# NaN test from row statistics, and batches 0 and 1 projected inside layer 1's attention

## The chip, the cores and the metric

One NeuronCore of a Trainium2 chip runs the whole program. The metric is the device time of one execution in microseconds (us). The engines are called PE (TensorE), DVE (VectorE), ACT (ScalarE), POOL (GpSimd) and SP (SyncE, which here only issues DMAs). They run their own instruction lists and meet at semaphores.

## The reference, cut to what matters

Two layers work on x of 4 batches x 512 tokens x 128 features (f32). Each layer has a cross attention to 32 context rows of 96 features, added to x, and then a mixture of 8 experts of which each token uses two, added too. In layer 1 the attention has 16 heads of 8 features:

```python
attn = jnp.einsum('bhqd,bhkd->bhqk', q, k) * scale
attn = jnp.clip(attn, -CLAMP, CLAMP)          # CLAMP = 10000
attn = jax.nn.softmax(attn, axis=-1)
attn = jnp.where(jnp.any(jnp.isnan(attn)), jnp.asarray(1.0 / Nkv, attn.dtype), attn)
x = jnp.einsum('bhqk,bhkd->bqhd', attn, v).reshape(B, Nq, Cq)
return x @ Wo + bo
```

So one NaN anywhere in the softmax of layer 1 turns all of its weights into 1/32. Its queries come from x normalised over the features (mean and variance of each row). The experts' router in layer 1 reads x after the attention, normalised again: silu(z @ rw1 + rb1) @ rw2 + rb2, of which the two largest logits choose the experts and their gates.

## The kernel before, in words

The order of work is written out by hand: each engine has one list of calls, and semaphores tie them together. There is no planner. A tile is 128 tokens; a batch b has 4 tiles t, and tile n = 4b + t runs from 0 to 15.

Stages in order of time: set-up and layer 0's attention and routing; layer 0's feed-forward `ffn(0)` over 39 tiles of routed rows; preparation of layer 1's keys (`prepare1`), in which x takes in what the experts gave back (`add_back`), batch by batch; layer 1's attention (`attention1`, one function of this name on each engine); behind it the router of layer 1; `ffn(1)`; the last additions and the stores.

Folded keys: PE multiplies the widened keys of a batch with the query weights, and ACT copies the result to `key_heads` (`copy_key_heads`). Scores of a tile are then one matmul (f32, two passes) of the normalised and transposed rows `zT_a` with `key_heads`.

The loop of `attention1` for tile n:
- PE: `scores1(n + 2)` into one of three banks (SCORES), `weigh(n - 1)` (8 small matmuls with the values and a column of ones), at the first tile of a batch `turn_a1` (four transposes of the next batch's z_a), in some iterations warm-ups (matmuls on zeros, `nothing`, L508), `turn_probs1(n)` (four transposes, L737), and at n = 6, 10, 14 `turn_att1` of the batch before.
- DVE: the maximum of each head (L1527), its clip (L1528, 128x16), the clip and subtraction over the 128x512 scores (L1532, called the main clip), which releases POOL; then `divide(n - 3)`. In the first tiles it also adds what came back for batches 2 and 3 and takes their statistics.
- POOL: `cap_shift(n)` (L451), a minimum with 0 over 128x512, then ACT may go on. POOL also makes the powers for rstd (`power_a`) and z_a of batches 1 to 3 (`normalise_a`, L460), batch 1's ahead of the loop, and sums what the experts gave back for batches 1 to 3 (`sum_back0`, L446).
- ACT: `find_nan(n)` (L1021), a tanh over the raw scores whose sum over the row goes to `nan_seen`, so that a NaN in any score survives in the sum; `copy_pT(n - 1)` (L1026), the exponential of tile n (L1046), `copy_zT1`, `copy_attT`.

At the end of the loop PE sums `nan_seen` over all partitions with a matmul with ones (L779) into bank 3, and DVE's `guard_against_nan` makes of it `guard_b` (which switches the row of the even-weights output on) and `keep_bits` (an all-ones or all-zero mask). `keep_att1(b)` (L1567) ands the turned attention of batch b with that mask in place. `output1(b)` projects: two bf16 matmuls with the even-weights rows (L798, L800) and 8 with Wo (L804). `add_attention1(b)` (L1252 to L1259) adds the output to x and takes mean and variance.

The router follows, batch by batch, all of it behind the loop: `power_r1` on POOL, batch 0's rows normalised by DVE (`normalise_first1`) and copied by ACT (`copy_rows1`), the others by DVE's `shift_rows1` and ACT's `normalise_rows`; `turn_r` (PE, L615), `copy_zT` (ACT), `hidden1` (PE, L630), `silu1` (ACT), `logits1` (PE, L623), `pick` (DVE, L1304 to L1318, finds the two best experts), `rank` (PE, L640 to L643, counts how many rows went to each expert ahead of these), `place` (DVE, L1336 to L1348) and `gate_rows` (L1368), and then POOL's `scatter_rows`, 8 indirect DMAs for each batch. The groups are batch 0, batch 1, and batches 2 and 3 together. `map_part` works out which expert each feed-forward tile has. SP loads the routed rows of tiles 0 to 4 and 5 to 12 when the first 6 and the first 10 tiles of tokens are scattered, and tiles 13 to 38 when all are.

## Time and profile before

| what | us |
|---|---|
| median of 3 runs | 333.37 (329.92 to 333.89) |
| the profiled execution | 333.04 |
| its span, first to last instruction | 331.3 |
| mean granted clock of TensorE | 0.942 of full speed |
| PE busy | 286.3 (86%) |
| DVE busy | 244.9 (74%) |
| ACT busy | 170.8 (52%) |
| POOL busy | 205.1 (62%) |

The profiled execution's own time is 1.74 us longer than its span. Times in the rows below count from the start of the span. A duration is that of one instruction, or of several merged ones where the row has an x2, x4 or the like. "DVE name L1532" is an instruction of DVE that writes the named tile and was issued by line 1532. A granted clock of 1.00 is 2.4 GHz and one of 0.50 is 1.2 GHz.

### The profile page before, as it was taken

The numbers are of one execution on the slowest core, as the hardware profiler recorded it, in microseconds if no ns is written. First come the engines' busy times: TensorE is split into PE (matmuls) and PEld (weight loads), VectorE is DVE, ScalarE is ACT, GpSimd is POOL, SyncE is SP. The second block draws the span as 40 slices with busy tenths as digits, with TensorE's granted clock in tenths as the row PEclk, the third lists the DMA queues.
The fourth block names the chain that finished last, engine by engine and source line by source line (L and its number), as shares of the span: only waits on it lengthen the run. The fifth ranks groups of instructions, "written<-read, shape, count | busy, mean of one in ns | idle before, by whom it ended". The sixth has DMA issues, their size and how long they took to land.

```text
span 331.3 us, 7662 instructions
## 1 busy us (share of the span) xinstructions
PE 286.3 (86%) x2070; PEld 232.3 (70%) x2070; DVE 244.9 (74%) x782; ACT 170.8 (52%) x388; POOL 205.1 (62%) x216
## 2 busy tenths in 40 slices
PE   8965968999999999875999998978799999999910
PEld 5831527999999997332667776544499999999900
DVE  3878984877777775978588869685788777777636
ACT  4305353677767774524367763651055656666600
POOL 2373777777775556479877532177777777756520
PEclk9997595999999999999699999997999999999985
DMA  5892124433432010599000000011334343310137
GB/s 165 279 296 61 49 66 110 110 106 106 108 103 68 26 40 14 172 382 272 0 2 1 2 1 0 2 42 49 100 108 116 99 106 98 96 43 27 36 107 273
DMA packets 30420, 31.82 MB, mean 96 GB/s; under 512 B 5814, under 2 KB 21140, under 8 KB 30380
## 3 DMA queue, kind: packets, MB, share of 16 engines
q1 hardware_dynamic: 23676, 20.10, 22.1%
q0 software_dynamic: 4544, 8.54, 7.8%
q10 hardware_dynamic: 2160, 2.69, 2.4%
q8 instruction: 19, 0.31, 0.4%
q14 instruction: 21, 0.17, 0.2%
HBM read 20.52 MB, written 11.70 MB: 97 GB/s over the span
## 4 chain that ended last, share of the span: by engine, by line
PE 63%; DVE 21%; ACT 5%; POOL 3%; issue 3%; DMA 3%; DVEq 1%; ACTq 0%; POOLq 0%
PE bank L686 21%; PE bank L698 20%; PE bank L748 4%; PE bank L508 4%; PE bank L731 3%; PE bank L676 2%; PE bank L737 2%; ACT row L951 2%; DMA back<-contrib 2%; PE bank L630 1%; DVE even_row L1222 1%; POOL z_a L460 1%; DVE hid L1461 1%; DVE bn_r L1240 1%; PE bank L623 1%
## 5 line engine op out<-in xcount | busy, mean ns | idle before, releaser
L427 POOL DMA_INDIRECT contrib<-y_out,xs x78 | 80.9, 1038 | 40.8 <-ACT y_out L998 29.8
L698 PE MATMUL bank<-w,hid 128*128 x624 | 84.1, 278 | 2.3 <-ACT hid L993 2.2
L686 PE MATMUL bank<-xT,staged 128*128 128x128 f32 x624 | 84.5, 280 | 1.8 <-DVE staged L1451 1.5
L439 POOL DMA_INDIRECT sent<-row,slot x64 | 63.3, 989 | 29.7 <-issue 17.9
L698 PEld LDWEIGHTS bank<-w,hid 128*128 128x128 f32 x624 | 76.7, 194 | 3.7 <-issue 3.6
L686 PEld LDWEIGHTS bank<-xT,staged 128*128 128x128 f32 x624 | 77.5, 195 | 2.5 <-issue 1.9
L1461 DVE TENSOR_TENSOR hid<-bank,staged 128x512 f32<-128x512 f32 x78 | 53.9, 691 | 29.7 <-PE bank L686 28.9
L993 ACT ACTIVATE hid<-hid 128x512 f32<-128x512 f32 x78 | 49.2, 630 | 41.6 <-DVE hid L1461 40.2
L508 PE MATMUL bank<-nothing 128*128 128x512 bf16 x198 | 54.8, 422 | 1.2 <-DVE nothing L1134 1.1
L1451 DVE COPY staged<-table 128x646 f32 (+1 forms) x78 | 41.1, 527 | 8.9 <-issue 3.9
L998 ACT ACTIVATE y_out<-y_raw,xs 128x128 f32<-128x128 f32 x78 | 31.3, 401 | 16.9 <-DVE y_raw L1471 11.8
L508 PEld LDWEIGHTS bank<-nothing 128*128 128x128 bf16 x198 | 20.4, 108 | 24.9 <-issue 9.9
L451 POOL TENSOR_SCALAR sc<-sc 128x512 f32<-128x512 f32 x16 | 23.8, 1487 | 10.1 <-DVE sc L1532 10.0
L1471 DVE TENSOR_TENSOR y_raw<-bank,staged 128x128 f32<-128x128 f32 x78 | 22.0, 282 | 4.5 <-PE bank L698 4.5
L676 PE MATMUL bank<-ident,xs 128*128 128x128 f32 x78 | 21.7, 278 | 3.0 <-DMA xs<-sent 3.0
L748 PEld LDWEIGHTS bank<-v_head,pT 128*128 128x128 f32 x128 | 17.1, 205 | 10.0 <-ACT pT L1026 9.0
L951 ACT ACTIVATE row<-x_sb,shift_r,rstd_r 128x256 f32<-128x256 f32 x28 | 14.5, 587 | 11.2 <-DVE shift_r L1269 11.2
L984 ACT ACTIVATE xT<-bank,staged 128x128 f32<-128x128 f32 x39 | 17.2, 442 | 3.6 <-DVE staged L1451 3.6
L748 PE MATMUL bank<-v_head,pT 128*128 128x36 f32 x128 | 17.9, 289 | 0.6 <-ACT pT L1026 0.5
L1527 DVE TENSOR_REDUCE max_all<-bank 128x16 f32<-128x512 f32 x16 | 11.0, 687 | 9.2 <-PE bank L731 9.1
L731 PE MATMUL bank<-y_out,zT_a 128*128 128x512 f32 x32 | 17.3, 634 | 0.3 <-ACT zT_a L931 0.3
L361 POOL TENSOR_TENSOR rstd<-var_eps,minus_half 128x4 f32<-128x4 f32 (+1 forms) x7 | 8.2, 1169 | 13.2 <-DVE var_eps L1124 11.0
(250 smaller groups left out, 364.4 us busy)
## 6 DMA issues: line engine op xcount, KB each, us to landing
xs<-sent SPq DMA_DIRECT2D x78, 66.0 KB, 1.9
table<-in_L_ffn_fc_w SPq DMA_DIRECT2D x1, 2048.0 KB, 8.9
back<-contrib SPq DMA_DIRECT2D x8, 256.0 KB, 4.7
back<-contrib ACTq DMA_DIRECT2D x8, 256.0 KB, 5.3
table<-in_L_ffn_we SPq DMA_DIRECT2D x1, 2048.0 KB, 11.5
contrib<-y_out,xs POOLq DMA_INDIRECT x78
sent<-pad_tile SPq DMA_DIRECT2D x18, 66.0 KB
sent<-row,slot POOLq DMA_INDIRECT x64, 2.3
```

The lines of the kernel that those rows point to most:

```text
L427: pool.indirect_dma_start(out=contrib[l], out_offset=bass.IndirectOffsetOnAxis(ap=xs[:, j, AT_DEST:AT_DEST + 1].bitcast(I32), axis=0), in_ ...
L439: pool.indirect_dma_start(out=sent[l], out_offset=bass.IndirectOffsetOnAxis(ap=slot[:, k, TB * b + t:TB * b + t + 1], axis=0), in_=row[:, ...
L508: mm(dst[:, :].rearrange("p (o q) -> p o q", o=4), nothing[:, :], nothing[:, :].unsqueeze(1).broadcast_to([P, 4, P]), start=True, stop=True)
L676: nc.tensor.transpose(bank[j % 2][:, 0:P], xs[:, j, 0:D], ident[:, :]).then_inc(sem("x_turned"), 1)
L686: m = mm(bank[2 + h][:, P * f:P * (f + 1)], staged[:, j % STAGED, P * f:P * (f + 1)], xT[:, h, :], start=True, stop=True)
L698: m = mm(bank[4 + h][:, 0:D], hid[:, h, P * f:P * (f + 1)], w2[:, one(e), f, :].rearrange("p o d -> p (o d)"), start=(f == 0), stop=(f == ...
L731: mm(bank[SCORES[n % 3]][:, :], zT_a[:, b % 2, P * t:P * (t + 1)], key_heads[:, b, :], start=True, stop=True).then_inc(sem("scores_done1"), 1)
L748: m = mm(bank[WEIGHED[n % 2]][:, w * c:w * (c + 1)], pT[:, n % 2, P * c:P * (c + 1)], v_head[:, n // TB, GROUP * c:GROUP * (c + 1), :].rea ...
L993: s.activation(hid[:, j % 2, :], hid[:, j % 2, :], func).then_inc(sem("hid_ready"), 1)
L998: s.activation(y_out[:, j, :], y_raw[:, j % 2, :], ACT.Copy, scale=xs[:, j, AT_GATE:AT_GATE + 1]).then_inc(sem("y_gated"), 1)
L1451: v.tensor_copy(staged[:, j % STAGED, 0:W_TABLE[l]], table[:, one(e), 0:W_TABLE[l]].rearrange("p o f -> p (o f)"))\
L1461: v.tensor_tensor(hid[:, h, :].rearrange("p (f q) -> p f q", f=FC), bank[2 + h][:, :].rearrange("p (f q) -> p f q", f=FC), staged[:, j % S ...
```

## The change

The NaN test no longer reads the scores. `nan_mark` has 16 columns for the row statistics of the tiles (mean - mean + rstd, made by DVE's `mark_rows` in tile 7) and 4 for the folded keys: the copies to `key_heads` become activations that also leave their row sum there. `find_nan` is gone, the scores have two banks instead of three, and PE takes the sum over partitions in tile 8, where DVE's guard follows.

POOL no longer normalises z_a for batches 1 to 3: DVE makes a shift (-mean x rstd, `shift_a1`) and ACT the rows (`normalise_a`). The keep of batches 0 and 1, their projections `output1(0)` and `output1(1)`, their additions with statistics, and batch 0's power, shift, rows (`normalise_rows(1, 0)`), `turn_r(0)` and `hidden1(0)` move into the loop. `turn_att1(2)` moves from n = 14 to n = 15. The order behind the loop changes: `output1(3)`, `turn_r(1)` and `hidden1(1)` now stand ahead of `rank(1, 0)` on PE, and on DVE `shift_rows1(2)` stands behind `gate_rows(1, 0)`. `normalise_first1`, `copy_rows1`, POOL's `normalise_a` and `z_r` are removed. The core of the diff:

```diff
@@ -232,9 +232,11 @@
...
-        SCORES = (2, 3, 6)
+        SCORES = (2, 3)
+        TURNED_R = (6, 5, 5, 5)
+        HIDDEN = (6, 0, 0, 0)
...
-        PROJECTED = (4, 3, 1, 4)
+        PROJECTED = (6, 0, 3, 4)
@@ -450,33 +452,20 @@
...
-            def normalise_a(b, t0, t1):
-
-                pool.wait_ge(sem("rstd_ready_a"), 3 + b + 1)
-                if t0 == 0:
-                    pool.wait_ge(sem("z_turned_a"), b)
-                for t in range(t0, t1):
-                    n = TB * b + t
-                    m = g.tensor_scalar(z_a[:, t, :], x_sb[:, n, :], mv[:, n, 0:1], rstd[:, n:n + 1], ALU.subtract, ALU.mult)
-                if t1 == TB:
-                    m.then_inc(sem("z_ready_a"), 1)
-
...
-                normalise_a(1, 0, TB)
-                sum_back0(3)
...
+                    if n == 0:
+                        sum_back0(3)
...
-                    if b < 2 and t == 2:
-                        normalise_a(b + 2, 0, 2)
-                    if b < 2 and t == 3:
-                        normalise_a(b + 2, 2, TB)
+                    if n == 11:
+                        power_r1(0)
@@ -607,12 +596,9 @@
...
-                if b == 0:
-                    pe.wait_ge(sem("z_ready_r"), 1)
-                else:
-                    pe.wait_ge(sem("rows_copied"), nth(1, b))
+                pe.wait_ge(sem("rows_copied"), nth(1, b))
...
-                    m = nc.tensor.transpose(bank[5][:, P * t:P * (t + 1)], z_r[:, t, :] if b == 0 else row[:, TB * b + t, 0, 0:D], ident[:, :])
+                    m = nc.tensor.transpose(bank[TURNED_R[b]][:, P * t:P * (t + 1)], row[:, TB * b + t, 0, 0:D], ident[:, :])
@@ -722,13 +708,13 @@
...
-                if n >= 3:
-                    pe.wait_ge(sem("nan_seen"), n - 2)
+                if n >= 2:
+                    pe.wait_ge(sem("clipped1"), n - 1)
...
-                mm(bank[SCORES[n % 3]][:, :], zT_a[:, b % 2, P * t:P * (t + 1)], key_heads[:, b, :],
+                mm(bank[SCORES[n % 2]][:, :], zT_a[:, b % 2, P * t:P * (t + 1)], key_heads[:, b, :],
@@ -755,6 +741,8 @@
...
+                if b == 2:
+                    pe.wait_ge(sem("var_ready_r"), nth(1, 1))
@@ -765,29 +753,32 @@
...
                 scores1(1)
-                scores1(2)
-                warm_up(5, bank[7])
+                warm_up(8, bank[7])
                 for n in range(NT):
                     b, t = divmod(n, TB)
-                    if 1 <= n and n + 2 < NT:
+                    if n + 2 < NT:
                         scores1(n + 2)
-                    if n >= NT - 2:
-                        pe.wait_ge(sem("nan_seen"), n)
-                        warm_up(3, bank[SCORES[(n - 1) % 3]])
-                    if n == NT - 1:
-                        pe.wait_ge(sem("nan_seen"), NT)
-                        mm(bank[3][:, 0:NT], ones_f[:, :], nan_seen[:, :], start=True, stop=True).then_inc(sem("nan_summed"), 1)
+                    if n == 8:
+                        pe.wait_ge(sem("rows_marked"), 1)
+                        mm(bank[6][:, 0:NT + BATCHES], ones_f[:, :], nan_mark[:, :], start=True, stop=True).then_inc(sem("nan_summed"), 1)
+                    if n == 9:
+                        output1(0)
+                    if n == 13:
+                        output1(1)
+                    if n == 14:
+                        turn_r(0)
+                    if n == 15:
+                        pe.wait_ge(sem("router_loaded1"), 16 * 3)
+                        hidden1(0)
                     if n >= 1:
...
                         turn_a1(b + 1)
-                    if 1 <= n < 5:
+                    if 1 <= n < 5 or n >= NT - 2:
                         warm_up(3, bank[4 + n % 2])
                     turn_probs1(n)
-                    if t == 2 and b >= 1:
-                        turn_att1(b - 1)
-                warm_up(3, bank[SCORES[(NT - 2) % 3]])
-                output1(0)
+                    if n in (6, 10, 15):
+                        turn_att1((6, 10, 15).index(n))
                 weigh(NT - 1)
@@ -822,23 +813,19 @@
...
-            pe.wait_ge(sem("router_loaded1"), 16 * 3)
...
-            output1(1)
+            warm_up(2, idle)
+            output1(2)
...
-            output1(2)
...
-            turn_r(0)
+            logits1(0)
...
-            hidden1(0)
-            warm_up(3, idle)
-            logits1(0)
-            warm_up(9, idle)
+            output1(3)
...
-            warm_up(2, idle)
+            warm_up(4, idle)
+            hidden1(1)
...
-            hidden1(1)
-            output1(3)
+            warm_up(4, idle)
@@ -932,7 +919,17 @@
...
-                s.copy(key_heads[:, b, :], bank[2 + b][:, :]).then_inc(sem("key_heads_ready"), 1)
+                s.activation(key_heads[:, b, :], bank[2 + b][:, :], ACT.Identity, accum_out=nan_mark[:, NT + b:NT + b + 1])\
+                    .then_inc(sem("key_heads_ready"), 1)
+
+            def normalise_a(b):
+
+                act.wait_ge(sem("shift_ready_a"), b)
+                act.wait_ge(sem("z_turned_a"), b)
+                for t in range(TB):
+                    n = TB * b + t
+                    m = s.activation(z_a[:, t, :], x_sb[:, n, :], ACT.Identity, bias=shift_a[:, n:n + 1], scale=rstd[:, n:n + 1])
+                m.then_inc(sem("z_ready_a"), 1)
@@ -945,23 +942,16 @@
...
-                act.wait_ge(sem("shift_ready_r"), b // 2 + 1 if l == 0 else PAIRS + b)
+                act.wait_ge(sem("shift_ready_r"), b // 2 + 1 if l == 0 else PAIRS + b + 1)
...
-            def copy_rows1():
-
-                act.wait_ge(sem("z_ready_r"), 1)
-                for t in range(TB):
-                    m = s.copy(row[:, t, :, 0:D], z_r[:, t:t + 1, :].broadcast_to([P, TOP, D]))
-                m.then_inc(sem("rows_copied"), 1)
-
...
-                s.activation(hidT[:, :], bank[0][:, :], ACT.Silu, bias=col[:, R_RB1:R_RB1 + 1]).then_inc(sem("router_silu"), 1)
+                s.activation(hidT[:, :], bank[HIDDEN[b]][:, :], ACT.Silu, bias=col[:, R_RB1:R_RB1 + 1]).then_inc(sem("router_silu"), 1)
@@ -1037,19 +1019,24 @@
...
                 copy_zT1(0)
+                normalise_a(1)
                 for n in range(NT):
                     b, t = divmod(n, TB)
-                    find_nan(n)
                     if n >= 1:
...
                         copy_zT1(b + 1)
-                    if t == 3 and b >= 1:
-                        copy_attT(b - 1)
+                    if n in (3, 7):
+                        normalise_a(2 + n // TB)
+                    if n in (7, 11, 15):
+                        copy_attT((7, 11, 15).index(n))
+                    if n == 12:
+                        normalise_rows(1, 0)
+                    if n == 14:
+                        copy_zT("r", 0, zT_r, bank[TURNED_R[0]])
                 copy_pT(NT - 1)
-                copy_attT(BATCHES - 1)
             widen_bq()
@@ -1077,12 +1064,11 @@
...
-            copy_zT("r", 0, zT_r, bank[5])
...
-            copy_rows1()
+            copy_attT(BATCHES - 1)
...
+            copy_zT("r", 1, zT_r, bank[5])
...
-            copy_zT("r", 1, zT_r, bank[5])
@@ -1522,7 +1501,9 @@
...
-                    scores = bank[SCORES[h]][:, :].rearrange("p (h k) -> p h k", k=KEYS)
+                    scores = bank[SCORES[n % 2]][:, :].rearrange("p (h k) -> p h k", k=KEYS)
+                    if n == 0:
+                        shift_a1(1)
@@ -1532,6 +1513,10 @@
...
+                    if n in (3, 7):
+                        shift_a1(2 + n // TB)
+                    if n == 7:
+                        mark_rows()
@@ -1539,10 +1524,30 @@
...
                         gather_a(b + 2)
-                guard_against_nan()
-                keep_att1(0)
+                    if n == 8:
+                        guard_against_nan()
+                        keep_att1(0)
+                    if n == 10:
+                        add_attention1(0)
+                    if n == 12:
+                        shift_rows1(0)
+                        keep_att1(1)
+                    if n == 14:
+                        add_attention1(1)
                 divide(NT - 3)
                 divide(NT - 2)
+
+            def shift_a1(b):
+
+                dve.wait_ge(sem("rstd_ready_a"), 3 + b + 1)
+                mine = slice(TB * b, TB * (b + 1))
+                v.scalar_tensor_tensor(out=shift_a[:, mine], in0=mv[:, mine, 0], scalar=-1.0, in1=rstd[:, mine], op0=ALU.mult, op1=ALU.mult)\
+                    .then_inc(sem("shift_ready_a"), 1)
+
+            def mark_rows():
+
+                then_wait(v.tensor_tensor(nan_mark[:, 0:NT], mv[:, :, 0], mv[:, :, 0], ALU.subtract))
+                v.tensor_tensor(nan_mark[:, 0:NT], nan_mark[:, 0:NT], rstd[:, :], ALU.add).then_inc(sem("rows_marked"), 1)
             def divide(n):
@@ -1556,7 +1561,7 @@
...
-                then_wait(v.tensor_reduce(nan_sum[:, :], bank[3][:, 0:NT], AX.X, ALU.add))
+                then_wait(v.tensor_reduce(nan_sum[:, :], bank[6][:, 0:NT + BATCHES], AX.X, ALU.add))
@@ -1616,19 +1621,15 @@
...
-            keep_att1(1)
-            add_attention1(0)
+            keep_att1(2)
...
-            keep_att1(2)
-            normalise_first1()
-            add_attention1(1)
+            shift_rows1(1)
...
-            shift_rows1(1)
...
-            shift_rows1(2)
...
+            shift_rows1(2)
```

## Rows read from the trace of the kernel before

**Rows 1.** Chain of waits, 145 to 160 us: start, length, engine and line.

```profile
148.01 3.59 POOL z_a L460 x4
151.60 1.23 POOL back L446
...
155.02 0.66 PE bank L737 x4
```

**Rows 2.** Timeline of DVE, its first clip in the tile loop.

```profile
148.87 0.69 DVE L1532 SCALAR_TENSOR_TENSOR sc<-bank,max_clip 128x512 f32<-128x512 f32 x1
```

**Rows 3.** Windows: length, busy PE, PEld, DVE, ACT, POOL, then PEclk, DMA, GB/s.

```profile
152.00:154.00 2.00, 0.31 (x3) 0.07 (x1) 1.93 (x8) 0.00 (x0) 2.00 (x2) 1.00 1.06 291
...
156.00:158.00 2.00, 2.00 (x9) 1.35 (x7) 1.10 (x3) 1.70 (x6) 2.00 (x2) 0.54 0.55 132
```

**Rows 4.** Timeline, 189 to 194 us, all engines: plain tiles 12 to 15.

```profile
189.18 0.69 DVE L1527 TENSOR_REDUCE max_all<-bank 128x16 f32<-128x512 f32 x1
...
189.87 0.63 PE L737 MATMUL bank<-ident,sc 128*128 128x128 f32 x4
...
190.29 0.69 DVE L1532 SCALAR_TENSOR_TENSOR sc<-bank,max_clip 128x512 f32<-128x512 f32 x1
...
191.20 1.06 PE L748 MATMUL bank<-v_head,pT 128*128 128x36 f32 x8
...
192.09 0.64 PE L737 MATMUL bank<-ident,sc 128*128 128x128 f32 x4
...
192.61 0.69 DVE L1532 SCALAR_TENSOR_TENSOR sc<-bank,max_clip 128x512 f32<-128x512 f32 x1
...
193.38 1.49 POOL L451 TENSOR_SCALAR sc<-sc 128x512 f32<-128x512 f32 x1 [0.84 <-DVE sc L1532]
```

**Rows 5.** Chain of waits, 204 to 235 us.

```profile
204.28 0.86 PE bank L508 x4
...
206.26 1.14 PE bank L630 x2
...
209.25 0.20 DVE logit L1304
...
212.14 0.09 DVE gap L1318
...
214.11 0.22 PE bank L798
...
215.47 0.70 DVE x_sb L1252
...
217.10 0.39 DVE mv_r L1257 x4
...
232.06 0.21 PE bank L640
...
232.62 0.22 DVE row_of L1338
...
234.11 0.18 DVE row L1368
```

**Rows 6.** Groups by line and form, 146 to 200 us: find_nan on ACT.

```profile
L1021 ACT ACTIVATE hid<-bank 128x512 bf16<-128x512 f32 x16 | 9.5, 594 | 2.9 <-DVE sc L1532 2.9
```

**Rows 7.** Timeline, 195.6 to 197 us: NaN sum's weight load, first keep.

```profile
195.66 0.41 PEld L779 LDWEIGHTS bank<-nan_seen,ones_f 128*128 128x128 f32 x2
...
196.92 0.69 DVE L1567 TENSOR_TENSOR back<-back,keep_bits 128x512 int32<-128x512 int32 x1
```

**Rows 8.** Timeline, 164 to 165 us: a POOL cap, DVE's addition of back.

```profile
164.16 1.49 POOL L451 TENSOR_SCALAR sc<-sc 128x512 f32<-128x512 f32 x1 [1.33 <-DVE sc L1532]
...
164.48 0.83 DVE L1504 TENSOR_TENSOR x_sb<-x_sb,back 128x512 f32<-128x512 f32 x1
```

**Rows 9.** SP timeline, load of tile 13; chain of waits, PE's tile 12.

```profile
259.76 0.36 SPq L328 DMA_DIRECT2D xs<-sent  x1
...
262.78 0.89 PE bank L686 x8
```

More of the change, by code:

```diff
@@ L161, in build @@
         shift_r = sb("shift_r", [P, BATCHES, TB])
-        z_r = sb("z_r", [P, TB, D])
         zT_r = sb("zT_r", [P, SEQ])
@@ L205, in build @@
         hid = sb("hid", [P, 2, F])
-        nan_junk = hid[:, 0, :].bitcast(BF16).rearrange("p (n k) -> p n k", n=2)
         y_raw = sb("y_raw", [P, 2, D])
@@ L212, in build @@
         max_clip = sb("max_clip", [P, NT, HEADS])
-        nan_seen = sb("nan_seen", [P, NT])
+        nan_mark = sb("nan_mark", [P, NT + BATCHES])
+        shift_a = sb("shift_a", [P, NT])
         nan_sum = sb("nan_sum", [P, 1])
@@ L488, in _ @@
             attention1()
-            for b in range(3):
+            for b in range(1, 3):
                 power_r1(b)
@@ L629, in hidden1 @@
                 pe.wait_ge(sem("zT_copied_r"), b + 1)
-                mm(bank[0][:, :], rw1[:, :], zT_r[:, :], start=True, stop=True).then_inc(sem("router_hidden"), 1)
+                mm(bank[HIDDEN[b]][:, :], rw1[:, :], zT_r[:, :], start=True, stop=True).then_inc(sem("router_hidden"), 1)
             def rank(l, i):
@@ L1014, in load_back @@
                     act.dma_start(back[:, b, 1, :, :], src.rearrange("(p t) d -> p t d", p=P)).then_inc(sem(f"back_{b}"), 16)
-            def find_nan(n):
-                act.wait_ge(sem("clipped1"), n + 1)
-                if n >= 2:
-                    act.wait_ge(sem("nan_seen"), n - 1)
-                s.activation(nan_junk[:, n % 2, :], bank[SCORES[n % 3]][:, :], ACT.Tanh, accum_out=nan_seen[:, n:n + 1])\
-                    .then_inc(sem("nan_seen"), 1)
             def copy_pT(n):
@@ L1270, in shift_rows0 @@
                                        op0=ALU.mult, op1=ALU.mult).then_inc(sem("shift_ready_r"), 1)
-            def normalise_first1():
-                dve.wait_ge(sem("rstd_ready_r"), 2 + 1)
-                for t in range(TB):
-                    m = v.tensor_scalar(z_r[:, t, :], x_sb[:, t, :], mv_r[:, 0, t, 0:1], rstd_r[:, 0, 0, t:t + 1], ALU.subtract, ALU.mult)
-                m.then_inc(sem("z_ready_r"), 1)
             def shift_rows1(b):
```

## The prediction

> **What bounds the kernel now.** I read the page's shares and slices first: PE is busy 86% of the span and nearly full in both feed-forward stages, while layer 1's attention and routing lie between them. The change touches only that middle, so I then read the chain of waits from there on, and beside it the timeline. The loop over 16 tiles opens late: POOL spends 3.59 us on batch 1's z_a and 1.23 us on a sum, though DVE's first clipped tile is out at 148.87 + 0.69; the cap runs only behind them (at 151.60 + 1.23 = 152.83) and PE's first turn of probabilities comes at 155.02 [rows 1, 2]. PE, nearly idle meanwhile, then works at half clock: 0.31 us busy in 152 to 154, granted clock 0.54 in 156 to 158 [rows 3]. From the fifth tile on the chain lies on PE. A plain tile is 2.22 us of PE (turn to turn) and 2.32 us on DVE (clip to clip, a short wait for POOL's cap inside) [rows 4]: the two engines are almost equally full, so DVE work put into this loop is not free. Behind the loop the chain runs through DVE, ACT and PE in turn: pick of batch 0 at 209.25, output of batch 3 at 214.11, its addition at 215.47 [rows 5]. From there to the next stage the change alters no order, so one number decides: when DVE starts batch 3's addition.
>
> **Part 1, the opening.** POOL no longer makes z_a, and its second sum goes behind the first cap. The cap follows a clip's start by 0.77 and PE's turn follows the cap by 2.19, 2.96 together [rows 1, 4]. So turn 0 can start at 148.87 + 2.96 = 151.8, 3.2 us early. ACT makes batch 1's z_a in four passes once DVE has given the shift, ahead of the first clip; a whole 128x512 pass there is 0.59 us [rows 6], so I put the four at 0.6 to 2.4 us and take 1.5: ready before turn 0, no wait. Tile 1: the sum now ends at 149.64 + 1.49 + 1.23 = 152.4; before, DVE's small clip of the maxima came out only with that sum's end, so I put its main clip at 152.5 and turn 1 at 155.5. The key copies gain an accumulator: I bound it by 0 and by find_nan's whole 0.59 each, 2.4 us for four, beside DVE's work on batch 0. ACT waits for that work afterwards: nothing. The banks go from three to two, and scores now wait for the clip two tiles back, which DVE has done by then: nothing, while PE is the bound.
>
> **Part 2, tiles 1 to 7.** With 8 warm-ups ahead instead of 5 and a shorter gap I expect full clock here. PE: 6 x 2.22, three rounds of three warm-ups (4 take 0.86 [rows 5], so 3 x 0.65), and two extra sets of four transposes (0.47 each; weighing follows turning by 1.33, of which 0.86 are scores [rows 4]): 16.2 us, turn 7 at 171.7. Removing find_nan takes 16 x 0.59 and its read-outs off ACT, which was no bound, and makes room for z_a, batch 0's rows and copies: counted at nothing. Without that room three z_a at 1.5 and batch 0's rows, about 6 us, would stand on ACT between copies that PE waits for. POOL's power for batch 0's rows stands behind cap 11 and ahead of cap 12, about 1 us; POOL is busy 1.49 of each 2.32 and takes it while DVE does the keep of tile 12: nothing. The matmul of the NaN sum waits for marks that DVE makes in tile 7; scores, weighing and turning stand behind it on PE, but DVE is then a tile ahead: nothing.
>
> **Part 3, the guard and what follows.** The NaN sum is at PE at 171.7 + 1.33 = 173.0 and, by the old distance from its weight load to the first keep (1.26 [rows 7]), that keep starts at 174.3; DVE idles some 1.5 us for it. This is the first loss. Then 0.69 for the keep, and 1.11 from a reduce to its clip [rows 4, 7]: clip 9 at 176.1. DVE is now the bound, for up to clip 15 it has 6 x 2.32 = 13.9, two additions with statistics (215.47 to 217.49, and a variance: 2.2 each, 4.4 [rows 5]), a keep 0.69 and shifts 0.2: 19.2 us, clip 15 at 195.3. Before, it was at 192.61 [rows 4]. So the lead of the opening has become a lag of 2.7 us, for some 7 us of DVE work moved forward. PE's two outputs (1.36 each, 214.11 to 215.47), turn_r and hidden lie beside that DVE work. Scores 11 to 15 wait for clips there.
>
> One more price belongs here. DVE's keep and the marks have two SBUF inputs, and POOL's caps run beside them: a full block could cost each most of one cap, 1.49 [rows 4], together up to 2.5 us. The nearest row is DVE's addition of `back` at 164.48, also two SBUF inputs, begun while POOL's cap ran (164.16 to 165.65): 0.83 us, so no full block [rows 8]; against the 0.69 of the keep that is 0.1 more, which I leave out. The Trainium skill (SBUF — State Buffer, Who interferes with whom) says that a DVE instruction with two SBUF inputs contends with a GpSimd instruction that reads SBUF. By it the sum would be 2.5 us higher; the row speaks against it here. It stays a small rival.
>
> **Part 4, behind the loop.** Turn 15 starts at 195.3 + 2.96 = 198.3. The third turning of attention (0.47) and its copy on ACT (0.6) now stand ahead of the last copy of probabilities, then 1.33 as before: weighing at 200.7. Weighing 0.89, two warm-ups 0.43, output 1.36, addition 2.2 and handovers 0.1: 205.7 is the pick of batch 0, 3.5 us before the old 209.25. Logits of batch 0 are ready by 205.5 (output end, turning 0.47, warm-ups 0.86, logits about 1.1). That z_a, projections and hidden units for batch 0 are earlier is thus worth those 3.5 us.
>
> But the order behind the pick is longer. Place now waits for a rank that stands on PE behind output 3, turn_r 1, four warm-ups and hidden 1; output 3 waits for a keep behind the pick. From the pick: 2.98, keep 0.69, output 1.36, turn 0.47, warm-ups 0.86, hidden 1.14, rank 0.56 [rows 5], then place and gate. For twice the tiles those take 234.29 - 232.62 = 1.67; I take 1.4. Sum 9.46: batch 3's addition at 215.1, 0.4 us before the old 215.47. The old distance was 6.2.
>
> PE has nothing to do from about 207 until the keep at 209.4. The only two-way bound for its clock is full and half. Half doubles hidden 1 and part of the rank: 0 to 1.8 us. The gap resembles that of 152 to 154 [rows 3], so I take 0.9.
>
> The scatters start with that gate and so about 1 us later than before; the first load that needs all of them goes out at 259.76 and PE works on the tile ahead of it at 262.78 [rows 9]. Both move later by nearly the same, so nothing is added. SP's and POOL's queues are otherwise passed by nothing.
>
> **Sum.** -0.4 + 0.9 = +0.5 us. The profiled execution took 333.04 (331.3 and 1.74 around it), near the median 333.37. So 333.5 us: no change, the measurement of this kernel telling apart about 2%.
>
> **The rivals.**
> A, the lead survives. If DVE finds the guard's sum ready (1.5 us) and the inserted work fills waits it already has (a wait inside each 2.32), the pick is at 203.4 and full clock holds: 333.0 - 0.4 - 2.3 = 330.3 us. For it: DVE waited for scores in the old loop. Against: those waits lie mostly in the half-clock tiles.
> B, slower: PE at half clock in the loop. In tiles 9 to 13 PE waits for clips, nearly 1 us a tile. If the clock falls to half over three tiles, each takes 4.4 us of PE (2 x 2.22) where DVE's work, spread evenly, takes 19.2 / 6 = 3.2: 3 x 1.2 = 3.6, 337.1 us. It decides once PE at half clock needs more than DVE, that is from the first such tile. Against: PE has work for over two thirds of that stretch, while it was nearly idle before the old fall. The Trainium skill (TensorE: Matmul & The Clock Gate, What's actually happening) has the gate depend on how busy PE has recently been; the half-clock rows agree.
> C, keep and marks blocked by caps: 333.5 + 2.5 = 336.0 us, with rows 8 against it.
>
> **How the numbers follow.** Forecast 0.55, A 0.25, B 0.12, C 0.08. The range of 329.5 to 338.0 us reaches a little past A and B. Over 2% faster (below 326.7) would need the whole lead and more: 0.05. Over 2% slower (above 340): 0.04. Within: 0.91.
>
> **What would show it.** Right: first turn of probabilities near 152; clock 1.0 from 154 on; DVE waiting for the NaN sum; clip 15 near 195, later than 192.61; pick near 206; rank over 4 us behind the pick's end; addition of batch 3 near 215. Wrong: clip 15 before 192.6, half clock in the loop, a keep of over 1 us, or a wait for rows at the feed-forward's 14th tile.

## The result, and the profile after

The changed kernel takes 335.52 us, median of 12 runs (333.12 to 337.36), against 333.37 (329.62 to 339.51) for 12 runs of the kernel before beside them: ratio 1.0084, 95% interval 1.0052 to 1.0115. That is 2 to 3 us slower, small but resolved; within the 2% called no change. The profiled execution has a span of 333.5 us (331.3 before).

The page after: busy shares, slices and the chain.

```profile
span 333.5 us, 7616 instructions
...
PE 285.6 (86%) x2066; PEld 232.7 (70%) x2066; DVE 246.1 (74%) x784; ACT 168.1 (50%) x372; POOL 193.3 (58%) x204
...
PEclk9997599999999999899999999699789999999975
...
PE 55%; DVE 16%; POOL 9%; DMA 7%; issue 6%; SPq 3%; ACT 3%; ACTq 1%; DVEq 0%; POOLq 0%
```

The line to stop at is the last: POOL holds 9% of the chain that ended last, where it held 3% before. Something of POOL's now sets the end.

The opening, DVE, ACT and POOL beside PE (timeline after; these rows answer to [rows 1, 2]):

```profile
147.33 1.27 POOL L448 TENSOR_TENSOR back<-back 128x512 f32<-128x512 f32 x1
...
147.40 1.22 DVE L1544 SCALAR_TENSOR_TENSOR shift_a<-mv,rstd 128x4 f32<-128x4 f32 x1 [1.11 <-POOL rstd L363]
...
148.65 1.65 ACT L931 ACTIVATE z_a<-x_sb,shift_a,rstd 128x128 f32<-128x128 f32 x4 [1.37 <-DVE shift_a L1544]
...
149.46 0.69 DVE L1513 SCALAR_TENSOR_TENSOR sc<-bank,max_clip 128x512 f32<-128x512 f32 x1
...
150.25 1.86 POOL L453 TENSOR_SCALAR sc<-sc 128x512 f32<-128x512 f32 x1 [1.65 <-DVE sc L1513]
...
152.82 0.66 PE L723 MATMUL bank<-ident,sc 128*128 128x128 f32 x4 [0.48 <-ACT sc L1028]
```

z_a takes 1.65 us on ACT instead of 3.59 on POOL, the cap follows its clip at once, and PE's first turn comes at 152.82 instead of 155.02, although this execution is 0.59 us late at the first clip (149.46 for 148.87) for reasons ahead of the change. Then the clock (windows after, against [rows 3]):

```profile
154.00:206.00 52.00, 48.80 (x312) 35.45 (x312) 43.04 (x138) 30.04 (x57) 27.03 (x20) 1.00 0.08 20
206.00:208.00 2.00, 0.00 (x0) 0.00 (x0) 1.73 (x11) 0.00 (x0) 0.20 (x1) 0.89 0.00 0
208.00:210.00 2.00, 1.36 (x6) 1.36 (x7) 0.70 (x2) 0.00 (x0) 0.00 (x0) 0.50 0.00 0
210.00:212.00 2.00, 2.00 (x10) 1.61 (x9) 0.00 (x0) 0.39 (x1) 0.00 (x0) 0.50 0.00 0
212.00:214.00 2.00, 2.00 (x6) 0.90 (x4) 0.00 (x0) 0.30 (x2) 0.00 (x0) 0.50 0.00 0
```

Full clock through the whole loop; half, 1.2 GHz, from 208 to past 214, after PE had nothing at all in 206 to 208. The guard and the rest of DVE's loop (timeline after, against [rows 4, 7]):

```profile
174.23 0.18 DVE L1564 TENSOR_REDUCE nan_sum<-bank 128x1 f32<-128x20 f32 x1 [2.12 <-PE bank L763]
...
174.95 0.69 DVE L1572 TENSOR_TENSOR back<-back,keep_bits 128x512 int32<-128x512 int32 x1
...
176.49 0.69 DVE L1513 SCALAR_TENSOR_TENSOR sc<-bank,max_clip 128x512 f32<-128x512 f32 x1
...
194.72 0.69 DVE L1513 SCALAR_TENSOR_TENSOR sc<-bank,max_clip 128x512 f32<-128x512 f32 x1
```

DVE stood 2.12 us for the NaN sum, and its clip 15 came at 194.72, later than the old 192.61 in spite of the early opening. The chain of waits behind the loop (start, length, engine and line), against [rows 5]:

```profile
205.03 0.20 DVE logit L1283
...
207.99 0.61 DVE back L1572
208.64 2.08 PE bank L795 x8
210.72 0.85 PE bank L601 x4
211.57 1.71 PE bank L497 x4
213.28 1.48 PE bank L616 x2
...
218.54 0.94 POOL sent L441
...
231.01 0.98 POOL sent L441
231.99 0.30 issue
232.29 2.27 DMA sent<-row,slot
...
237.64 3.38 DMA xs<-sent
241.07 0.47 PE bank L662
```

Read it downwards: pick of batch 0, the keep of batch 3, output 3 (2.08 us where it took 0.91), turning, warm-ups, hidden 1, then place and gate, four rows on ACT, and from there scatter behind scatter on POOL until the twelfth, whose rows PE waits for. Before, the chain went past the scatters, from place of the last batch over DVE's tile table to its staging of the first tile's weights (chain before):

```profile
232.62 0.22 DVE row_of L1338
...
238.15 0.56 DVE staged L1451
...
238.85 1.14 PE bank L686 x8
```

Three rows after the change carry the loss: place, whose wait of 6.30 was spent on what the order had put ahead of its rank, the addition of batch 3 (before: 215.47 [rows 5]), and the first scatter (before: 215.15).

```profile
215.01 0.19 DVE L1317 TENSOR_TENSOR row_of<-bank,region_at 128x32 f32<-128x32 f32 x1 [6.30 <-PE bank L629]
...
216.25 0.68 DVE L1238 TENSOR_TENSOR x_sb<-x_sb,bank 128x512 f32<-128x512 f32 x1
...
217.11 1.10 POOL L441 DMA_INDIRECT sent<-row,slot  x1 [10.91 <-DVE row L1347]
```

### The profile page after: what moved, and what is told of

The parts are those of the page before. It is cut to its first block, busy times and chain, and to the rows that moved or that the text cites. A ratio compares the mean times of both kernels' runs of the same rounds, so it can differ in the third digit from the quotient of the medians.

```text
span 333.5 us, 7616 instructions
## 1 busy us (share of the span) xinstructions
PE 285.6 (86%) x2066; PEld 232.7 (70%) x2066; DVE 246.1 (74%) x784; ACT 168.1 (50%) x372; POOL 193.3 (58%) x204
## 4 chain that ended last, share of the span: by engine, by line
PE 55%; DVE 16%; POOL 9%; DMA 7%; issue 6%; SPq 3%; ACT 3%; ACTq 1%; DVEq 0%; POOLq 0%
PE bank L672 19%; PE bank L684 19%; POOL sent L441 6%; PE bank L734 3%; PE bank L497 3%; PE bank L717 2%; PE bank L662 2%; DMA back<-contrib 2%; DMA sent<-row,slot 2%; DMA xs<-sent 2%; PE bank L723 2%; DMA x_sb<-in_x 2%; SPq L327 1%; ACT row L948 1%; DVE even_row L1208 1%
## 5 line engine op out<-in xcount | busy, mean ns | idle before, releaser
L429 POOL DMA_INDIRECT contrib<-y_out,xs x78 | 78.6, 1008 | 44.1 <-ACT y_out L988 33.1
L497 PE MATMUL bank<-nothing 128*128 128x512 bf16 x194 | 53.0, 418 | 1.1 <-DVE nothing L1120 1.1
L1430 DVE COPY staged<-table 128x646 f32 (+1 forms) x78 | 42.6, 546 | 10.3 <-issue 5.8
L948 ACT ACTIVATE row<-x_sb,shift_r,rstd_r 128x256 f32<-128x256 f32 x32 | 16.5, 587 | 12.1 <-DVE shift_r L1255 11.2
L734 PEld LDWEIGHTS bank<-v_head,pT 128*128 128x128 f32 x128 | 15.7, 191 | 8.7 <-ACT pT L1008 7.5
L662 PEld LDWEIGHTS bank<-ident,xs 128*128 128x128 f32 x78 | 11.3, 145 | 9.4 <-issue 4.8
L734 PE MATMUL bank<-v_head,pT 128*128 128x36 f32 x128 | 16.6, 276 | 1.5 <-ACT pT L1008 1.4
```

What stands on the lines that cost most here:

```text
L429: pool.indirect_dma_start(out=contrib[l], out_offset=bass.IndirectOffsetOnAxis(ap=xs[:, j, AT_DEST:AT_DEST + 1].bitcast(I32), axis=0), in_ ...
L497: mm(dst[:, :].rearrange("p (o q) -> p o q", o=4), nothing[:, :], nothing[:, :].unsqueeze(1).broadcast_to([P, 4, P]), start=True, stop=True)
L662: nc.tensor.transpose(bank[j % 2][:, 0:P], xs[:, j, 0:D], ident[:, :]).then_inc(sem("x_turned"), 1)
L734: m = mm(bank[WEIGHED[n % 2]][:, w * c:w * (c + 1)], pT[:, n % 2, P * c:P * (c + 1)], v_head[:, n // TB, GROUP * c:GROUP * (c + 1), :].rea ...
L1430: v.tensor_copy(staged[:, j % STAGED, 0:W_TABLE[l]], table[:, one(e), 0:W_TABLE[l]].rearrange("p o f -> p (o f)"))\
```

## The experiments

Distances in the profiles are given from clip 0, from clip 15 or from the scatter, since clip 0 itself lies between 148.01 and 151.62 from one profile to the next. All ratios are against the kernel before, timed beside each experiment; the experiment has 12 runs or 6 (e5, e6, e10, e11). A profile shows one execution, which can lie a few us from the median: e3's took 328.25 us, e6's 334.21 and e10's 332.27, against medians of 330.89, 337.22 and 329.6. SCATTER below is the theory that layer 1's first scatter sets the end.

**e1_rank_first**: the changed kernel, rank(1, 0) ahead of output 3 on PE, and on ACT the ratio for batch 0's gates ahead of the copy of batch 1's turned rows, as before the change.

```diff
-            output1(3) ... turn_r(1), warm_up(4), hidden1(1)
-            rank(1, 0)
+            rank(1, 0)
+            output1(3) ... turn_r(1), warm_up(4), hidden1(1)
```

> The changed kernel with rank(1, 0) directly behind the logits of batch 0 on PE (ahead of output 3, turn_r 1 and hidden 1), and ACT's ratio of batch 0 ahead of its copy of batch 1's turned rows, as before the change. Theory ORDER (the loss is that place, gate and the first scatters of batch 0 wait for a rank queued behind output 3, turning, warm-ups and hidden 1 at half clock): place goes on some 6 us earlier, at about 209 instead of 215.0, the first scatter starts near 211 instead of 217.1, batch 3's addition near 211 instead of 216.25, the feed-forward no longer waits for its first rows, and the time falls by 3 to 5 us, to about 331.5 us (0.99 of before). Rival LOOP (the loss is the DVE work moved into the tile loop, clip 15 being 2 us late, and the order behind the loop costs nothing): the time stays at the changed kernel's 335.5 us.

331.71 us, 0.9991 (0.9954 to 1.0028), where 0.99 was expected: faster than the changed kernel, no faster than before. Pick to scatter fell from 12.08 to 5.81, yet the end came only 2.4 us sooner behind clip 15. Output 3 is still at half clock (1.92 us), and staging comes only 0.7 sooner. So the order is the loss, but past some point another path takes over.

**e2_warm_gap**: the changed kernel, PE kept busy over the gap.

```diff
-            warm_up(2, idle)
+            warm_up(18, idle)
             output1(3)
```

> The changed kernel with 18 warm-ups instead of 2 on PE ahead of output 3, so that PE isn't idle from 205.8 to 208.6. Theory CLOCK (a good part of the loss is the half clock from 207 to 215 that this idle stretch brings): granted clock 1.0 in 206 to 216, output 3 to rank in 4.4 us instead of 6.4, place about 2.3 us earlier, time 333.2 us. Theory ORDER alone expects the same sign, since the queue ahead of the rank gets shorter, and the queue's remaining 4 us still costing. Rival: the scatters are bound elsewhere and the time stays at 335.5 us.

333.75 us, 1.0061 (1.0033 to 1.0089). The clock is 1.00 from 204 to 212, and pick to scatter is 9.75 instead of 12.08: the half clock cost 2.3 us there, the order itself the other 3.9 of the 6.2 us by which that distance had grown (5.90 before). This split rests on the profiles; timed, the interval overlaps that of the changed kernel (1.0052 to 1.0115).

**e3_keep_early**: the changed kernel, DVE's keep of batch 3 ahead of the pick.

```diff
+            keep_att1(3)
             pick(1, 0)
-            keep_att1(3)
```

> The changed kernel with DVE's keep of batch 3 ahead of the pick of batch 0 instead of behind it; PE's order is as in the changed kernel. Output 3, turn_r 1 and hidden 1 then run beside the pick. Theory ORDER: pick 0.7 us later, but the rank is free when the pick ends, place near 209, no idle stretch of PE and no half clock there, time about 331.5 us, like the run with the rank first. Rival LOOP: 335.5 us or, for the later pick, 336 us.

330.89 us, 0.9970 (0.9934 to 1.0006). The pick is 0.6 later, scatter and end 5.6 sooner behind clip 15: output 3 fills PE's gap, no half clock up to 212, pick to scatter 5.89. One DVE operation of 0.69 us, one place earlier, is worth 1.1% against the changed kernel (0.9970 to 1.0084).

**e4_half_alone**: the kernel before with the opening's half of the change alone: marks and key accumulators in place of find_nan, z_a on ACT, POOL's sum behind the first cap. Nothing moves into the loop; guard, banks and PE's order stay.

> The kernel before with one half of the change alone: NaN test from row statistics and folded keys, z_a on ACT, POOL's second sum behind the first cap. Outputs, additions, batch 0's router input and the order behind the loop stay as before, with three banks of scores and the guard at the loop's end. Theory (the opening's lead of some 4 us is real and DVE then runs plain tiles at 2.32 us): clip 15 near 187.5 instead of 192.61, everything behind it earlier by about 5 us, time 328.5 us, ratio 0.985. Rival (the lead is eaten by the loop's own bound whatever moves into it): clip 15 at 192 and 333 us.

329.4 us, 0.9929 (0.9891 to 0.9968): faster, but by less than the 0.985 expected. Clip 15 is 38.19 us behind clip 0, against 43.74 before and 45.26 after, and starts at 188.80 (187.5 expected).

**e5_half_early**: e4, and behind the loop output 3 at once and its keep ahead of the pick.

```diff
-            warm_up(9, idle)
+            warm_up(2, idle)
+            output1(3)
+            warm_up(1, idle)
...
-            output1(3)
...
+            keep_att1(3)
             pick(1, 0)
-            keep_att1(3)
```

> The half-alone kernel with DVE's keep of batch 3 ahead of the pick of batch 0 and output 3 on PE directly behind the logits of batch 0 (two warm-ups ahead of it, one behind, in place of nine). Theory ORDER: nothing then stands between the gate of batch 0 and batch 3's addition, which comes about 1.1 us earlier against the first clip than in the half-alone kernel; the scatters start at the same distance. Time 0.5 to 1 us below the half-alone kernel, near 328.7 us, about 0.990 of before. Rival SCATTER (the 32 scatters and the loads behind them bound the feed-forward once its start comes over 4 us earlier): the time equals the half-alone kernel's.

328.23 us, 0.9858 (0.9818 to 0.9898): the lowest ratio of all, 1.4% under the kernel before, and 0.7% under e4, where 0.990 was expected and the rival had no difference from e4. The two intervals only just touch.

**e6_order_alone**: the kernel before, with nothing but PE's order behind the loop changed.

```diff
-            rank(1, 0)
             hidden1(1)
             output1(3)
+            rank(1, 0)
```

> The kernel before with only PE's order behind the loop changed: rank(1, 0) behind hidden 1 and output 3 instead of ahead of both. Nothing of the loop is touched. Theory ORDER: place of batch 0 waits until about 215.7 instead of 213.04 on the kernel before's scale, the scatters start 2.7 us later, batch 3's addition 1.5 us later, and the first rows are late for the feed-forward: 1.5 to 2.7 us slower, about 1.006. Rival LOOP: no difference, 1.000.

337.22 us, 1.0124 (1.0073 to 1.0176), twice the 0.6% expected. It is the cleanest run, for only PE's order differs. Behind clip 15 the first scatter comes 2.6 later (25.16 for 22.54), batch 3's addition 1.4 later, DVE's first staging not at all (45.55 for 45.54), and the end 3.4 later. Of scatter and staging only the scatter moved; PE's waits for rows in 226 to 300 grew from 0.5 to 3.1 us, and POOL holds 15% of the chain that ended last instead of 3%. The profile by itself doesn't show the loss from clip 0 on, since its loop ran 3.7 us faster at full clock; that comes from the timed ratio.

**e7_guard_late**: the changed kernel, guard and keep 0 in tile 9, output 0 in tile 10, addition of batch 0 in tile 11.

```diff
-                    if n == 8:
+                    if n == 9:
...
-                    if n == 10:
+                    if n == 11:
```

> The changed kernel with DVE's guard and first keep one tile later (tile 9), output 0 in tile 10 and its addition in tile 11; the NaN sum on PE stays in tile 8. Theory: DVE's wait of 2.1 us for the NaN sum goes away, since DVE clips tile 9 in that time, and clip 15 comes 1.5 to 2 us earlier against the first clip (43.3 instead of 45.3 us behind it); with the order behind the loop unchanged the time falls by as much, to 333.8 us. Rival (the wait only moved: DVE or PE waits for output 0 or the addition instead): clip 15 where it was, 335.5 us.

332.47 us, 0.9990 (0.9958 to 1.0023), 0.9% under the changed kernel. DVE finds the NaN sum ready, and clip 15 is 43.77 behind clip 0 instead of 45.26. From pick to scatter it is 10.70 instead of 12.08, too: the half clock ended earlier (0.72 granted in 210 to 212 and 1.00 in 212 to 214, for 0.50 in both). So 1.5 of the gain is the wait, and 1.4 is in the stretch behind the pick; why the clock came back sooner is open.

**e8_warm_ffn**: the changed kernel with 28 warm-ups instead of 18 ahead of the feed-forward.

> The changed kernel with 28 instead of 18 warm-ups ahead of the feed-forward, so that PE isn't idle from 235.8 to 237.5 while the late rows are awaited. Theory CLOCK: the half clock of the first tiles (a first up-projection of 1.91 instead of 1.13 us) goes, 1 to 1.5 us faster, 334.3 us. Theory ORDER (the rows' landing decides, the tiles behind it catch up anyway): the third tile's rows land at the same time, gain under 0.5 us.

335.57 us, 1.0080 (1.0048 to 1.0112): no change. The clock of 238 to 244 went from about 0.5 to 1.00, and still nothing was won, for PE waits for rows, at the second tile and then at the sixth:

```profile
239.08 0.33 PE L662 MATMUL bank<-ident,xs 128*128 128x128 f32 x1 [0.79 <-DMA xs<-sent]
...
248.99 0.33 PE L662 MATMUL bank<-ident,xs 128*128 128x128 f32 x1 [2.21 <-DMA xs<-sent]
```

Full clock put PE some 2 us ahead by the fourth tile (its rows turned at 242.83 instead of 244.75). The sixth tile opens the second group of loads; PE reached it at 248.72 without a wait in the changed kernel, and here its rows came at 248.99. Between the twelfth scatter's landing and that load SP was issuing the whole time: five loads and four writes of padding rows.

**e9_pool_delay** and **e11_pool_delay4**: the kernel before, POOL held up ahead of its first scatter by two or four more powers over values that nobody reads any more (the diff is e9's; e11 has `range(4)`).

```diff
+                if l == 1 and b == 0 and t0 == 0:
+                    for d in range(2):
+                        g.tensor_tensor(rstd_r[:, d, 1, :], var_r[:, d, 1, :], minus_half[:, 0:TB], ALU.pow)
```

> The kernel before with two extra powers (128x4, 1.0 us each, on values that nobody reads in layer 1) on POOL between the gate of batch 0 and the first scatter of layer 1. DVE, PE and ACT are untouched. Theory SCATTER (in all profiles but one the span ends 115.5 to 117.7 us behind layer 1's first scatter, so the queue of 32 scatters sets the end as soon as it starts later than in the kernel before; margin there about 0.5 to 1 us): the first scatter 2.1 us later, 1 to 2 us slower, about 1.005. Rival ADDITION (batch 3's addition and the chain through pick of batches 2 and 3 set the end, as the prediction had it): no difference, 1.000.

333.73 us, 1.0006 (0.9972 to 1.0039). SCATTER's 1.005 lies outside that interval, but it was meant for a scatter 2.1 later; the scatter came only 1.5 later, for POOL had idled a little there. Less the margin of 0.5 to 1 us, that leaves 0.5 to 1 us of loss, and the interval holds both that and none. Too little to tell.

> As the POOL-delay run, with four extra powers instead of two: the first scatter of layer 1 starts about 3.5 us later than in the kernel before (26 us behind clip 15 instead of 22.5), DVE, PE and ACT untouched. The run with two moved the first scatter by 1.5 us and showed 1.0006, from 0.9972 to 1.0039, which holds both theories. Theory SCATTER with a margin of 0.5 to 1 us in the kernel before: 2.5 to 3 us slower, 1.008 to 1.009. Rival ADDITION: 1.000.

337.0 us, 1.0103 (1.0047 to 1.0158).

```profile
214.15 3.93 POOL L439 TENSOR_TENSOR rstd_r<-var_r,minus_half 128x4 f32<-128x4 f32 x4 [5.11 <-DVE row L1371]
...
218.26 1.12 POOL L442 DMA_INDIRECT sent<-row,slot  x1 [0.18 <-issue]
```

The scatter is 3.4 later behind clip 15, batch 3's addition not at all (22.85 for 22.86), and the end 4.2 later. That the addition decides is thus refuted. The run doesn't part scatter from staging: POOL's power for batch 3 stood behind the delay too, and staging came 3.3 later. e6 does part them.

**e10_late_early**: e7 and e3 together.

> The whole change with both repairs: guard one tile later (as in the guard-late run) and the keep of batch 3 ahead of the pick of batch 0 (as in the keep-early run). Theory: the two gains add, since one is in the loop (1.5 us) and the other behind it (7 us at the first scatter); first scatter about 60 us behind the first clip, time equal to the half-early kernel's within 0.5%, about 0.987 of before. Rival: they overlap, and the time is that of the keep-early kernel, 0.997.

329.6 us, 0.9883 (0.9828 to 0.9939): the two gains add (0.9% and 1.1% against the changed kernel, together 2.0%).

**e12_loop_alone**: the changed loop, with the old order behind it. Beside PE's order, shown here, ACT's ratio for batch 0 stands again ahead of the copy of batch 1's turned rows, and DVE's `shift_rows1(2)` ahead of the keep of batch 3.

```diff
-            warm_up(2, idle)
-            output1(3)
+            warm_up(9, idle)
             turn_r(1)
-            warm_up(4, idle)
-            hidden1(1)
+            warm_up(2, idle)
             rank(1, 0)
-            warm_up(4, idle)
+            hidden1(1)
+            output1(3)
```

> The changed kernel's loop, with the order behind the loop on PE, ACT and DVE as in the kernel before as far as the moved calls allow: turn_r 1, rank of batch 0, hidden 1, output 3, and the shift of batch 2 ahead of the keep of batch 3. Theory ORDER: the first scatter comes about 6 us behind the pick of batch 0 as in the kernel before, instead of 12; the time falls by 3 to 4 us against the changed kernel and is that of the rank-first run or a little below, 0.995 to 0.999, and not below the half-alone kernel's 0.993, since the moves inside the loop bring nothing by themselves. Rival LOOP: 1.008 as the changed kernel.

330.93 us, 0.9953 (0.9915 to 0.9992), as expected. Its chain is the old one again, over place and DVE's table, with no scatter in it:

```profile
230.90 0.23 DVE row_of L1316
...
234.72 0.24 DVE first_f L1397
235.74 0.31 DVEq L1426
236.47 0.51 DVE staged L1429
237.11 1.14 PE bank L672 x8
```

All profiles side by side, in us: clip 15 from clip 0; then from clip 15 the first scatter, DVE's first staging of the feed-forward, and the end; last, pick of batch 0 to first scatter.

```
          c0..c15  scatter  staging     end  pick..scatter
before      43.74    22.54    45.54  138.69    5.90
after       45.26    22.39    42.81  138.78   12.08
e1          45.26    16.11    42.11  136.38    5.81
e2          45.26    20.06    43.69  137.08    9.75
e3          45.26    16.80    38.81  133.23    5.89
e4          38.19    22.52    45.96  140.20    5.87
e5          38.21    22.17    42.81  137.65    5.53
e6          40.02    25.16    45.55  142.06    8.53
e7          43.77    21.00    41.41  136.54   10.70
e8          45.25    22.43    42.85  139.14   12.12
e9          43.67    24.01    44.21  140.42    7.37
e10         43.78    16.80    38.48  135.10    5.89
e11         41.89    25.96    48.79  142.90    9.32
e12         45.25    16.18    40.83  133.76    5.87
```

The end is, to 1.1 us, the later of scatter + 116.4 and staging + 93.2, in 13 of the 14 (e10 is 1.9 off). The two constants are fitted to this table, so they describe it and are no law. Two causes of what is left over can be read in the traces. In e1 PE waited 2.28 us for the staging and then worked at half clock (0.50 granted in 238 to 240), while e12, with the same wait (2.22), kept 1.00 there; their ends follow the staging by 94.3 and 92.9. In e10 PE waited once more at the sixth tile, as the row shows, and went on at half clock; the twentieth scatter, the last that this tile's load needs, took 3.60 us to land.

```profile
244.32 0.43 PE L662 MATMUL bank<-ident,xs 128*128 128x128 f32 x1 [2.19 <-DMA xs<-sent]
```

That wait is there in e4 (1.03), e5 (2.10) and e8 (2.21) too, so the rows of the sixth tile are a third path, which the two constants leave out.

Before, both paths ended together: 22.54 + 116.4 = 138.9 and 45.54 + 93.2 = 138.7. After, staging came 2.7 sooner and the scatter didn't: 138.8 against 136.0.

## Why the prediction was off

The forecast was 333.5 us (329.5 to 338.0), +0.5 on its own profile; the span rose by 2.2 and the median to 335.52. That lies inside the range, but the path on which the time was lost isn't the one that the sum followed, and two errors cancelled on the way to its last term.

- **The opening (part 1) held.** Turn 0 was put at 151.8 and came at 152.82, of which 0.59 was there already at the first clip; ACT's z_a took 1.65 for 1.5. e4 shows that this half is worth 0.7% by itself.
- **The clock in the loop (part 2) held**: 1.00 throughout, so rival B (half clock in the loop) did not occur. But the half clock of the old loop, on which the lead partly rested, is not in every execution: in e6, whose loop is the old one, the granted clock was 1.00 from 154 on and clip 15 came 40.02 behind clip 0, not 43.74 (e9 43.67, e11 41.89, with the same loop).
- **The guard and the moved work (part 3) held**: clip 15 at 194.72 for 195.3. DVE's wait was 2.12 for 1.5. "Some 7 us of DVE work moved forward" is near what after and e4 differ by, 45.26 - 38.19 = 7.1, of which 1.5 was the wait and 5.6 work. Rival A (the lead survives) needed that wait gone; e7 took it away and won 1.5 at clip 15, still 5.6 short of e4. Rival C (keeps blocked by caps) fell: keep 1, begun within POOL's cap, took its plain time.

```profile
186.19 1.49 POOL L453 TENSOR_SCALAR sc<-sc 128x512 f32<-128x512 f32 x1
...
186.74 0.68 DVE L1572 TENSOR_TENSOR back<-back,keep_bits 128x512 int32<-128x512 int32 x1
```

- **The pick** came at 205.03, predicted 205.7. From clip 0 it is 55.57, in e4 54.84: putting outputs, additions and batch 0's router input into the loop cost 7.1 at clip 15 and gave back 6.3 at the pick. Nothing net, which e12 (0.9953) beside e4 (0.9929) says too, with intervals that overlap.
- **The order behind the pick (part 4) was seen, and its half clock sized too small.** From pick to addition I had 9.46 + 0.9; it took 11.22. The half clock was priced on hidden 1 and rank alone, and it began at output 3: e2 measures 2.3. The pick, 0.7 early, hid most of this error, so that the addition, at 216.25, lay only 0.25 from the forecast 215.1 + 0.9 = 216.0: luck, not a right sum.
- **The step that failed is "one number decides: when DVE starts batch 3's addition", and with it "nothing is added" for the scatters.** I saw that they would start later, and weighed that only against the load of tile 13. The first rows need the first twelve scatters, and they come 1.27 us apart (from 217.11 to 232.29 for eleven steps is 1.38, one of POOL's powers in between). PE waited for rows 2.8 us in 226 to 300, against 0.5 before. The scatter came 1.96 later and the end 2.2 later, which accounts for the rise. e6 shows the scatter moving the end with staging unchanged (+1.2% timed), and e11 shows it moving with the addition unchanged (+1.0%).

So where did the opening's gain go? Up to the pick little of it was lost: 7.1 us were put into the loop, 1.5 of them DVE's wait for the NaN sum (e7), and 6.3 came back at the pick. There the changed kernel was still early, by 43.74 + 16.64 - 55.57 = 4.8 us from clip 0 (1.1 to 4.8 us against the four profiles that have the old loop: 56.65 in e6, 58.53 in e11, 60.31 in e9). The order behind the pick then spent 6.2 and left it 1.4 late at the scatter.

**What stays open.** How much the opening's half is worth in a typical execution. e4's profile is 5.6 us ahead at the scatter from clip 0, but its clip 0 was 1.7 later than in the profile before, and the timed gain is 2.4 us. A late clip 0 doesn't need the change: with the opening as before, e6 and e11 have it at 150.42 and 150.41, and e4 at 150.61. The lead depends on how often the old loop falls to half clock, and four profiles of it don't say that. And nothing was run on numbers that are not finite: by the code, an infinity in the folded keys leaves an infinite row sum, which equals itself and passes the test, so a NaN that such an infinity makes in the score matmul would escape the new test and not `find_nan`.

## What to carry to other kernels

Before saying that a delay is hidden, test it against the first consumer of a queue as well as the last: here 32 scatters come 1.27 us apart, and the tile that needs twelve was tighter than the one that needs all; where the first tiles ran sooner or at full clock (e4, e5, e8, e10), PE waited at the one that needs twenty. When two paths end together, as they did here, shortening one is worth nothing and lengthening the other costs in full; read both. And where an order by hand puts a small operation of one engine (a keep of 0.69 us) behind a long group, count what waits behind it on the next engine: moving it up was worth 1.1%, the change's opening half 0.7%.

## What the runs showed of the hardware that was not expected

- A DVE operation of 128x4 with two SBUF inputs, 0.15 us elsewhere, took 1.22 us at 147.40 and ended with POOL's sum of two SBUF inputs (147.33 + 1.27). DVE's one-input small clip was held beside such a sum too: 1.17 us at 151.69 in the kernel before, until the sum's end (151.57 + 1.26). Beside POOL's one-input cap, DVE's two-input keep (0.68) and addition (0.83 [rows 8]) ran without a block; where the addition began first, at 150.07 after the change, it took 0.68 and the cap 1.86 instead of 1.49. The Trainium skill (SBUF — State Buffer, Who interferes with whom) has a DVE instruction with two SBUF inputs contend with a GpSimd instruction that reads SBUF; the first pair agrees, the keep doesn't, and the additions show a stretch of 0.1 to 0.4 us and no full block, so the measurement decides. The POOL operation's second SBUF input is one thing in which the rows differ, though no run varied it alone.
- PE without work from 205.8 to 208.6 came back at 1.2 GHz and stayed there past 214 though it was then full. Bridging the gap (e2, e3) kept 2.4 GHz up to 212, and in e2's profile was worth 2.3 us of that chain.
- Half clock at the start of the feed-forward was free: e8 removed it and the time stood, since rows, not PE, were late (2.21 us of waiting at the sixth tile instead of none).
